# A two-layer graph network on one core: the 0/1 masks of the adjacency matrix move from VectorE to GpSimd

## The edit

GpSimd makes the mask of each group in one pass with two comparisons, (adj == 0) == 0, with the same waits; VectorE keeps only the additions.

```diff
@@ block.gpsimd
-            pool.wait_ge(wmax_part, 1)
-            nc.gpsimd.partition_all_reduce(wm[:, 3:4], wm[:, 2:3], P, RMAX).then_inc(wmax_all, 1)
+
+            for n in range(strips * groups):
+                g = n % SLOTS
+                pool.wait_ge(adj_in[g], 16 * (n // SLOTS + 1))
+                if n >= 2:
+                    pool.wait_ge(rank_done, 2 * GROUP * (n - 1) + 2)
+                nc.gpsimd.tensor_scalar(mask[:, g % 2].rearrange("p k i -> p (k i)"), adj[:, g, :], 0.0, 0.0,
+                                        ALU.is_equal, ALU.is_equal).then_inc(mask_ready, 1)
+                if n == groups - 1:
+                    pool.wait_ge(wmax_part, 1)
+                    nc.gpsimd.partition_all_reduce(wm[:, 3:4], wm[:, 2:3], P, RMAX).then_inc(wmax_all, 1)
@@ block.vector
-            def masks(s, b, g, first, start):
+            def row_sums(s, b, g, first, start):
                 n = s * groups + b * SLOTS + g
                 dve.wait_ge(adj_in[g], 16 * (s * blocks + b + 1))
-                if not (first and start and g < 2):
-
-                    dve.wait_ge(rank_done, 2 * GROUP * (n - 1) + 2)
-                nc.vector.tensor_scalar(mask[:, g % 2].rearrange("p k i -> p (k i)"), adj[:, g, :], 0.0, None,
-                                        ALU.not_equal).then_inc(mask_ready, 1)
-
-            def row_sums(s, b, g, first, start):
-                n = s * groups + b * SLOTS + g
@@ sweep_block
-                    masks(s, b, g, first, start)
```

More of the change, by code:

```diff
@@ L944, in _ @@
             piece_h(0)
-            masks(0, 0, 0, True, True)
             piece_statistics(1)
-            masks(0, 0, 1, True, True)
             piece_h(1)
             piece_statistics(2)
-            masks(0, 0, 2, True, True)
             piece_variance(2)
             piece_h(2)
-            masks(0, 0, 3, True, True)
             piece_statistics(3)
@@ L956, in _ @@
             piece_variance(3)
-            masks(0, 1, 0, True, False)
             piece_h(3)
             row_sums(0, 0, 3, True, True)
-            masks(0, 1, 1, True, False)
             piece_statistics(4)
             row_sums(0, 1, 0, True, False)
-            masks(0, 1, 2, True, False)
             piece_variance(4)
@@ L966, in _ @@
             piece_h(4)
-            masks(0, 1, 3, True, False)
             row_sums(0, 1, 2, True, False)
```

## The program it belongs to

```python
# layer 0
deg   = sum(adj, axis=1)
neigh = adj @ h / (deg + 1)
x     = x + concat([h, neigh]) @ W.T
# layer 1
support = h @ weight
mask = (adj != 0)
rank = cumsum(mask, axis=1)
k    = min(rank[:, -1:], 100)
pos  = rank - (rank[:, -1:] - k)
w    = mask * where(pos > 0, 0.5 ** (k - pos), 0)
x    = x + w @ support + bias
```

## Baseline

| | us |
|---|---|
| time before, median of 2 runs | 1239.38 (1238.17 to 1240.58) |
| the profiled execution, its own time | 1240.22 |
| its span in the trace | 1238.5 |
| TensorE busy | 1204.3 (97%) |
| VectorE busy | 1072.4 (87%) |
| ScalarE busy | 703.3 (57%) |
| GpSimd busy | 17.2 (1%) |
| DMA, mean over the span | 291 GB/s |

### Profiler output for the unedited kernel

The page is one execution under the profiler, slowest core; times in us unless marked ns, Lnnn a source line. Parts: engine busy times, 40 slices in busy tenths (PEclk is TensorE's granted clock), DMA queues, the critical chain, the costliest instruction groups (busy, mean ns, idle before and its releaser), DMA issues.

```text
span 1238.5 us, 22027 instructions
## 1 busy us (share of the span) xinstructions
PE 1204.3 (97%) x8146; PEld 551.3 (45%) x8146; DVE 1072.4 (87%) x577; ACT 703.3 (57%) x1174; POOL 17.2 (1%) x31
## 2 busy tenths in 40 slices
PE   3989999999999999999999999999999999999998
PEld 1534454445444544454444444444445444544443
DVE  5799989998998899889878997798778977898886
ACT  1655646665665566556555555455455555568885
POOL 2000000000000000000000000000000000000000
PEclk9999999999999999999999999999999999999999
DMA  8769978998896789768776896676667776368885
GB/s 343 272 261 408 374 271 339 375 376 319 337 375 259 288 340 382 285 261 340 295 255 244 324 341 239 246 280 264 248 235 272 273 256 231 110 224 309 291 308 175
DMA packets 44751, 359.94 MB, mean 291 GB/s; under 512 B 5568, under 2 KB 5568, under 8 KB 28288
## 3 DMA queue, kind: packets, MB, share of 16 engines
q1 hardware_dynamic: 32592, 314.98, 66.7%
q10 hardware_dynamic: 11520, 41.95, 10.9%
q0 software_dynamic: 560, 1.84, 0.4%
HBM read 312.61 MB, written 44.04 MB: 288 GB/s over the span
## 4 chain that ended last, share of the span: by engine, by line
PE 92%; DVE 4%; issue 2%; POOL 1%; DMA 1%; ACT 0%; ACTq 0%; SPq 0%; POOLq 0%; DVEq 0%
PE l L402 34%; PE rank_a L376 9%; PE rank_a L379 9%; PE rank_b L379 8%; PE rank_b L376 8%; PE part L500 7%; PE part L552 6%; PE rank_a L552 2%; PE rank_b L552 2%; PE tr L418 1%; PE sup L450 1%; DVE mask L855 1%; DVE deg_acc L867 1%; PE tr L426 1%; PE tr L478 1%
## 5 line engine op out<-in xcount | busy, mean ns | idle before, releaser
L402 PE MATMUL l<-adj,h_all 128*64 128x512 f32 x2048 | 528.6, 595 | 1.2 <-ACT neigh_t L627 1.2
L867 DVE TENSOR_TENSOR deg_acc<-deg_acc,adj 128x4096 f32<-128x4096 f32 x118 | 521.5, 4419 | 0.0
L855 DVE TENSOR_SCALAR mask<-adj 128x4096 bf16<-128x4096 f32 x128 | 293.3, 2291 | 87.3 <-PE rank_b L379 84.4
L602 ACT ACTIVATE code<-rank_a 128x512 uint8<-128x512 f32 x320 | 191.2, 597 | 277.2 <-PE rank_a L379 270.7
L613 ACT ACTIVATE w_direct<-rank_a 128x512 int16<-128x512 f32 x192 | 114.6, 597 | 203.3 <-PE rank_a L379 203.3
L379 PE MATMUL rank_a<-mask,here 128*64 128x512 bf16 x1024 | 197.9, 381 | 20.3 <-POOLq L349 20.3
L376 PE MATMUL rank_a<-mask,carry 128*64 128x512 bf16 x1008 | 195.4, 383 | 6.7 <-DVE mask L855 6.0
L379 PE MATMUL rank_b<-mask,here 128*64 128x512 bf16 x1024 | 197.5, 381 | 0.0
L376 PE MATMUL rank_b<-mask,carry 128*64 128x512 bf16 x1008 | 194.4, 381 | 0.0
L602 ACT ACTIVATE code<-rank_b 128x512 uint8<-128x512 f32 x320 | 189.8, 593 | 0.6 <-PE rank_b L379 0.5
L402 PEld LDWEIGHTS l<-adj,h_all 128*64 128x64 f32 x2048 | 145.9, 138 | 96.4 <-issue 9.4
(11 more groups left out here) (103 smaller groups left out, 527.3 us busy)
## 6 DMA issues: line engine op xcount, KB each, us to landing
adj<-adj_t SPq DMA_DIRECT2D x128, 2048.0 KB, 8.7
codes<-code ACTq DMA_DIRECT2D x80, 512.0 KB, 6.3
adj<-codes SPq DMA_DIRECT2D x80, 512.0 KB, 4.6
h_strip<-h_all SPq DMA_DIRECT2D x8, 256.0 KB, 5.5
x_all<-x_t SPq DMA_DIRECT2D x3, 512.0 KB, 14.8
out_t<-t_a POOLq DMA_DIRECT2D x4, 256.0 KB, 5.3
out_t<-t_c POOLq DMA_DIRECT2D x3, 256.0 KB, 5.2
x_all<-x_t SPq DMA_DIRECT2D x2, 256.0 KB, 3.7
```

The costliest lines, as they stand in the source:

```text
L402: ins = nc.tensor.matmul(l0_ps[F * c:F * c + F, :], h_all[:, tiles - 1 - (b * BLOCK_TILES + g * GROUP + k), :], adj[:, g, cols], start=sta ...
L602: nc.scalar.activation(code[:, g, k, c * CHUNK:(c + 1) * CHUNK], rank_ps[c][:], ACT.Relu).then_inc(relu_done, 1)
L855: nc.vector.tensor_scalar(mask[:, g % 2].rearrange("p k i -> p (k i)"), adj[:, g, :], 0.0, None, ALU.not_equal).then_inc(mask_ready, 1)
L867: nc.vector.tensor_tensor(deg_acc[:], deg_acc[:], adj[:, g, :], ALU.add).then_inc(deg_added, 1)
```

## Measured

The edit cost 101.2% of the run time.

The changed kernel takes 2492.03 us (median of 2 runs, 2489.7 to 2494.37) against 1239.38 us: ratio 2.0121, 95% interval 2.0039 to 2.0202. It is slower by a factor of two. The span of its profiled execution is 2488.0 us.

A forecast was written before the change was run, and what follows sets the result against it. The prediction took TensorE to bound the kernel (1204.3 us busy). It added 104 us of turns between additions and masks to 1239 us, giving 1343 us, 8 in 10 between 1234 and 1440.

The forecast's parts named there:

- the direction: Whole kernel: slower by over 2%, chance 0.73; within 2%, 0.24; faster by over 2%, 0.03.
- the length of a mask on GpSimd: Each of 128 GpSimd passes over 4096 columns: 3.6 us at 0.84 ns a column, fitting alone into 6.0 us.
- The third case of the prediction: GpSimd masks slowed by second comparison and type change: 5 us each, 9.6 us a group with turns, about 1500 us.
- The turns between addition and mask: VectorE's two-tensor addition (4.42 us) and GpSimd's mask (3.6 us) take turns, not run together; called the weak step.
- The price of the turns at a mask of 3.6 us: In 80 groups with stored codes: 1.3 us each over 6.9 us, 104 us in all.
- The cycle: One addition and one mask in turn per group: 4.42 + 3.6 = 8.0 us, 8.2 with handovers.
- the groups of 8.6 us: 48 groups using codes directly: 8.2 us just fits; a mask caught behind a whole addition loses 0.3 us at most.
- The gain: Taking 128 masks (293.3 us) off VectorE wins little: TensorE idles 7 us at most from 20 to 140 us.

## Afterwards

### Why the prediction was wrong

The prediction was 1343 us, with 1234 to 1440 as its range; the time is 2492 us. It had the direction, by a mechanism that exists, but put the length of a mask too low by a factor of four, and that length carries nearly all of the loss.

TensorE works through adj in groups of four tiles, each with one mask. In the kernel before, 80 groups, whose codes are stored, take it 6.9 us each, and 48, whose codes are used at once, take 8.6 us.

**The step that failed: the length of a mask on GpSimd, put at 3.6 us.** The prediction drew it from GpSimd's selections on 64 and 128 columns (238 and 292 ns, 0.84 ns a column) and carried it to 4096 columns of another instruction. A pass of two comparisons takes 13.97 us, 3.41 ns a column, alone and on an idle chip too. It is this length that doubles the time: 3.6 us would fit into the 6.0 us between the moment when a mask may start and the moment when TensorE needs it, 13.97 us does not, so TensorE waits for the mask in nearly every group (111 of 128). In the changed kernel a mask starts every 18.0 us on average ((2301.71 - 11.74) / 127, first to last start): 13.97 of the pass, 1.80 of waiting for VectorE, 2.2 of idle time before it, mostly until TensorE has ranked a first tile. The time follows the length of the pass when only that is changed: with a pass of 3.60 us on the same columns (multiply-add instead of comparisons, so without true masks) the kernel took 1293.47 us, with one comparison (10.54 us) 1941.71 us, with two 2492.03 us. With true masks of two comparisons on 1056 of the 4096 columns, the shortest 3.77 us long, it took 1295.03 us.

**What makes the pass long.** Not the types, not the load of the chip, and only in a quarter the second comparison: one comparison takes 10.5 us, two 14.0, and so do pairs with minimum or maximum, while multiply-add, add-multiply and a plain copy with the same change of type take 3.60 us. A single multiplication also takes 10.5 us. The estimate of 3.6 us fits the fast forms and no other, and nothing in the selections it came from told the forms apart: that it met these was luck. The Trainium skill, "GPSIMD Engine Reference", section "4.1 Engine selection", says that a one-input elementwise operation runs at roughly line rate on GpSimd. By this case that holds for multiply-add and copy (0.88 ns a column, where VectorE's addition takes 1.08), not for comparisons, which are three to four times as long; the measurement decides. Why these forms alone are short, no run shows.

**The third case of the prediction** saw that the second comparison might lengthen the mask, but put it at 5 us and the time at 1500 us, outside the range that was given; it gave the right sign to the doubt and no price from a row.

**The turns between addition and mask are real.** The prediction held that the addition of two tensors and the mask would not run together. In the changed kernel a mask that begins inside an addition is longer by what is left of it, up to 4.3 us, and without the additions the kernel took 2261.85 us, 230 us less. So these turns are worth 230 of the 1253 us of loss, at this length of the mask; what smaller steps of VectorE lose behind a mask is not in the 230.

**The price of the turns at a mask of 3.6 us was put at 104 us, and is about 29.** With the pass of 3.60 us the whole loss was 55 us (1293.47 against 1238.31 us), and not all of it is turns. The cycle was put at 8.0 to 8.2 us and came to 7.74, 0.28 less than 4.42 + 3.60, as each of the two engines starts about 0.14 us before the other ends. And the cycle was charged to all 80 groups with stored codes, where only 34 intervals show it: 34 times (7.74 - 6.9) is 29 us. Over the whole sweep TensorE's idle time that ends with a mask, the very start left out, is 29.8 us against 6.0 us in the kernel before. Of the groups of 8.6 us, 37 intervals keep that length, as predicted.

**A term that the prediction did not have: GpSimd's reduction between two masks.** GpSimd makes one reduction over all partitions at the end of the first strip, and now it stands between two masks. With the pass of 3.60 us TensorE is idle there for 16.2 us, more than a quarter of the 55; in the changed kernel it is idle for 21.2 us, the 17.8 us of a mask included, and in the kernel before not at all. GpSimd's 10.3 us behind the reduction have no wait that the profile shows, and their cause stays open.

**The gain was small by the trace of before.** The prediction said that TensorE, busy throughout, could win only a few microseconds from 293.3 us taken off VectorE. In the kernel before it waits 6.0 us in all for masks. No run takes the masks off VectorE without adding them elsewhere, so this rests on that row alone.

**TensorE's clock adds a little.** From 300 to 700 us it has 0.76 of full speed granted in the changed kernel, where it was at 1.00 before; the wait between a mask's end and the next mask's start is 2.13 or 2.14 us in 92 of 127 cases, against 1.27 us in the cycle of 7.74 us with the pass of 3.60 us, where the clock is at 1.00 (224 to 257 us). The changed kernel's own rows show it: the rank products behind an idle time of 9.60 us come every 0.43 us, at 1.2 GHz (the clock granted from 598.70 to 600.70 us is 0.50), and those of the next tile every 0.22 us, at 2.4 GHz (1.00 from 602.00 to 603.50 us). That is 0.87 us a group, 92 times that about 80 us, by this estimate; no run holds the clock and lengthens the masks.

Those rows of the changed kernel's timeline, TensorE behind the mask that ended at 598.74 us:

```profile
598.79 0.64 PE L385 MATMUL rank_a<-mask,carry 128*64 128x512 bf16 x2 [9.60 <-POOL mask L356]
...
599.22 0.63 PE L388 MATMUL rank_a<-mask,here 128*64 128x512 bf16 x2
599.65 0.63 PE L385 MATMUL rank_b<-mask,carry 128*64 128x512 bf16 x2
...
602.10 0.38 PE L385 MATMUL rank_a<-mask,carry 128*64 128x512 bf16 x2
...
602.32 0.38 PE L388 MATMUL rank_a<-mask,here 128*64 128x512 bf16 x2
```

### What to carry to other kernels

Price an operation on GpSimd by the very pair of operations, at the very size: here 4096 columns took 3.6, 10.5 or 14.0 us by the pair alone. Before work goes to an idle engine, compare its length there with the time between the event that permits it and the moment that it is needed (6.0 us here), and not with the busy time that it frees. Where GpSimd reads SBUF beside additions of two tensors on VectorE, count what one waits for the other, and count it only in the groups whose period is shorter than the two together. And look at what else the engine does between the new passes: one reduction between two masks left TensorE idle for 16 us.

### What the runs showed of the hardware

- GpSimd's tensor_scalar over 128x4096: multiply-add or add-multiply 3.60 us, one operation (comparison or multiplication) 10.5 us, two with a comparison, minimum or maximum 14.0 us; 2048 columns of two comparisons 7.07 us. Giving a single multiplication a second operation, an addition of 0, made it three times as fast (10.56 to 3.60 us).
- The two engines do not shut each other out for equal times. GpSimd waits for the end of VectorE's addition, but for 0.11 to 0.14 us, and then makes its whole pass. A VectorE addition of two tensors is let in 2.7 us before the end of a pass of 13.97 us, 1.87 us before the end of one of 10.54 us, and 0.15 us before the end of one of 3.60 us. But a VectorE tensor_scalar on 8 columns, 0.17 us long, was held until the mask's very end, 13.10 us. The Trainium skill, "SBUF — State Buffer", section "Who interferes with whom", says of a VectorE instruction in a mode that uses both of its port pairs that whichever engine issues first has the shared pair for its whole instruction, and that an instruction with two SBUF inputs contends with GpSimd's reads. The row of the tensor_scalar agrees with the first, and the lengthened masks and additions with the second; the additions show besides that a step with two inputs can slip into the tail of a slow pass.
- Around GpSimd's one reduction over all partitions (0.38 us long) between two masks, GpSimd was idle for 7.0 to 10.3 us before the next mask in the changed kernel and all its variants, with no wait that the profile shows.
- A slower partner can cost less: with one comparison instead of two a mask lost 3.43 us of its own and another 0.93 us of waiting, as the additions then queued behind the mask rather than ahead of it (15.77 us a mask on average against 11.40).
